# Scores three units ahead, shifts split on GpSimd, and each unit's shifted product ahead of the next scores

## The diff under test

VectorE's `shift_halves` becomes three GpSimd instructions, with the scaled maxima in a tile of their own (MS). TensorE keeps scores three units ahead instead of two, and in each slot issues the shifted product before the scores. The transposed maxima of the first half go to bank PQ instead of PX. The slots of the other work move: `stack`, `keys`, `sums`, `queries_back` and `shift_back` on TensorE, `shift_out`, `normalise` and `stacked_out` on VectorE, two copies on ScalarE. `normalise` multiplies once over 256 columns instead of twice over 128, and GpSimd's addition to X becomes two instructions and comes one stage later.

```diff
--- before.py
+++ after.py
@@ -63,11 +63,12 @@
         QT = [sb(f"QT{i}", [128, JP, G * 128], fp16) for i in range(3)]
         NM = [sb(f"NM{i}", [128, 2, 2, 2, G], fp32) for i in range(2)]
         MP = sb("MP", [128, 2, 2, 2, G], fp16)
+        MS = [sb(f"MS{i}", [128, 2, 2, G], fp32) for i in range(2)]
         MT = [sb(f"MT{i}", [32, 128], fp16) for i in range(2)]
         P = [sb(f"P{i}", [128, KVH, G * 128], fp32) for i in range(2)]
         OS = [sb(f"OS{i}", [128, G * 128], fp32) for i in range(2)]
         RC = [sb(f"RC{i}", [128, G, 4, 2], fp32) for i in range(2)]
-        AO = [sb(f"AO{i}", [128, 2, 4, G, D], fp32) for i in range(2)]
+        AO = [sb(f"AO{i}", [128, G, 4, 2, D], fp32) for i in range(2)]
         ST1 = sb("ST1", [128, B, 6], fp32)
         MV1 = sb("MV1", [128, B, 2], fp32)
         VE1 = sb("VE1", [128, B], fp32)
@@ -145,7 +146,7 @@
         q_ready, hi_ready, lo_ready = sem("q_ready"), sem("hi_ready"), sem("lo_ready")
         qtr_done, qt_ready = sem("qtr_done"), [sem(f"qt_ready{i}") for i in range(2)]
         s_done, max_done = sem("s_done"), sem("max_done")
-        mh_ready, mp_ready, mtr_done, mt_ready = sem("mh_ready"), sem("mp_ready"), sem("mtr_done"), sem("mt_ready")
+        ms_ready, mh_ready, mp_ready, mtr_done, mt_ready = sem("ms_ready"), sem("mh_ready"), sem("mp_ready"), sem("mtr_done"), sem("mt_ready")
         m_ld = [sem(f"m_ld{i}") for i in range(2)]
         t_done, exp_done = sem("t_done"), sem("exp_done")
         pv_done, os_ready, otr_done = sem("pv_done"), sem("os_ready"), sem("otr_done")
@@ -252,8 +253,26 @@
             def add_attention(b):
 
                 pool.wait_ge(ao_ready, b + 1)
-                nc.gpsimd.tensor_tensor(X[:, b, :], X[:, b, :], AO[b % 2][:, :, :, :, :].rearrange(
-                    "p s c g d -> p (s c g d)"), ALU.add).then_inc(x1_ready, 1)
+                for s in range(2):
+                    xs = X[:, b, s * 128:s * 128 + 128].rearrange("p (c g d) -> p c g d", c=4, g=G)
+                    last = nc.gpsimd.tensor_tensor(xs, xs, AO[b % 2][:, :, :, s, :].rearrange("p g c d -> p c g d"),
+                                                   ALU.add)
+                last.then_inc(x1_ready, 1)
+
+            def shift_halves(b, hf):
+
+                pool.wait_ge(max_done, NC * b + 4 * hf + 4)
+                if b or hf:
+                    pool.wait_ge(mtr_done, 2 * b + hf)
+                scaled = MS[hf][:, :, :, :].rearrange("p s a g -> p s (a g)")
+                high = MP[:, :, 0, :, :].rearrange("p s a g -> p s (a g)")
+                nc.gpsimd.tensor_scalar(scaled, NM[b % 2][:, hf, :, :, :].rearrange("p s a g -> p s (a g)"), 1.0 / SHIFT,
+                                        None, ALU.mult).then_inc(ms_ready, 1)
+                pool.wait_ge(ms_ready, 2 * b + hf + 1)
+                nc.gpsimd.tensor_copy(high, scaled).then_inc(mh_ready, 1)
+                pool.wait_ge(mh_ready, 2 * b + hf + 1)
+                nc.gpsimd.tensor_tensor(MP[:, :, 1, :, :].rearrange("p s a g -> p s (a g)"), scaled, high,
+                                        ALU.subtract).then_inc(mp_ready, 1)
 
             inverse_roots(0)
             for r in range(2):
@@ -270,19 +289,25 @@
             nc.gpsimd.memset(va[1][:, :, :, 17 + D:32], 0.0).then_inc(v_ready, 1)
 
             for t in range(-1, B + 1):
+                if has(t, 0):
+                    shift_halves(t, 1)
                 if t in (0, 2, 5):
                     inverse_roots({0: 2, 2: 3, 5: 4}[t])
-                if has(t, -1):
-                    add_attention(t - 1)
+                if has(t, -2):
+                    add_attention(t - 2)
                 if has(t, 3):
                     layer_norm(t + 3, 1 if t + 3 < GB else (t + 3) // GB + 1)
                     high_queries(t + 3)
+                if has(t, 1):
+                    shift_halves(t + 1, 0)
+                if has(t, 3):
                     pool.wait_ge(hi_ready, halves_of(t + 3))
                     low_queries(t + 3, slice(0, QH))
                 if t == B - 2:
                     pool.wait_ge(ve2_ready, 1)
                     nc.gpsimd.tensor_tensor(RS2[:, :], VE2[:, :], HALF[:, 0:GB], ALU.pow).then_inc(rs2_ready, 1)
 
+            add_attention(B - 1)
             for n in range(1, NG):
                 pool.wait_ge(ve2_ready, n + 1)
                 nc.gpsimd.tensor_tensor(RS2[:, :], VE2[:, :], HALF[:, 0:GB], ALU.pow).then_inc(rs2_ready, 1)
@@ -393,10 +418,10 @@
                             act.wait_ge(pv_done, 2 * (t - 2) + c // 4 + 1)
                         nc.scalar.activation(P[t % 2][:, c, :], PT_[c % 2][:, :], ACT.Exp,
                                              scale=SCALE).then_inc(exp_done, 1)
-                    if c == 2 and has(t, -1):
+                    if c == 3 and has(t, -1):
                         act.wait_ge(pv_done, 2 * t)
                         nc.scalar.copy(OS[(t - 1) % 2][:, :], PO[:, :]).then_inc(os_ready, 1)
-                    if c == 3 and has(t, 2):
+                    if c == 1 and has(t, 2):
                         stacked_out(t + 2)
                     if t == -1:
                         if c == 0:
@@ -406,7 +431,7 @@
                             keys_out(c - 3)
                     if t in (0, 1) and c in (1, 6):
                         sign(0, 2 * t + c // 6)
-                    if t == 1 and c == 5:
+                    if t == 1 and c == 3:
                         keys_out(6)
                     if t in (2, 3) and c in (1, 6):
                         sign(1, 2 * (t - 2) + c // 6)
@@ -564,25 +589,11 @@
                 nc.vector.tensor_reduce(NM[b % 2][:, c // 4, c % 2, c // 2 % 2, :], PS_[u % 3][:, :].rearrange(
                     "p (g t) -> p g t", g=G), AX.X, ALU.max, negate=True).then_inc(max_done, 1)
 
-            def shift_halves(b, hf):
-
-                dve.wait_ge(max_done, NC * b + 4 * hf + 4)
-                if b or hf:
-                    dve.wait_ge(mtr_done, 2 * b + hf)
-                nc.vector.tensor_scalar(MP[:, :, 0, :, :].rearrange("p s a g -> p s (a g)"),
-                                        NM[b % 2][:, hf, :, :, :].rearrange("p s a g -> p s (a g)"), 1.0 / SHIFT, None,
-                                        ALU.mult).then_inc(mh_ready, 1)
-                dve.wait_ge(mh_ready, 2 * b + hf + 1)
-                nc.vector.scalar_tensor_tensor(MP[:, :, 1, :, :].rearrange("p s a g -> p s (a g)"),
-                                               NM[b % 2][:, hf, :, :, :].rearrange("p s a g -> p s (a g)"), 1.0 / SHIFT,
-                                               MP[:, :, 0, :, :].rearrange("p s a g -> p s (a g)"), ALU.mult,
-                                               ALU.subtract).then_inc(mp_ready, 1)
-
             def shift_out(b, hf):
                 dve.wait_ge(mtr_done, 2 * b + hf + 1)
                 if b:
                     dve.wait_ge(m_ld[hf], 16 * b)
-                nc.vector.tensor_copy(MT[hf][:, :], PXh[0:32, 0:128]).then_inc(mt_ready, 1)
+                nc.vector.tensor_copy(MT[hf][:, :], (PQh, PXh)[hf][0:32, 0:128]).then_inc(mt_ready, 1)
 
             def stacked_out(b):
 
@@ -601,12 +612,11 @@
                 dve.wait_ge(rc_ready, b + 1)
                 if b >= 2:
                     dve.wait_ge(x1_ready, b)
-                for s in range(2):
-                    last = nc.vector.tensor_tensor(
-                        AO[b % 2][:, s, :, :, :].rearrange("p c g d -> p g c d"), by_head[:, :, :, s, 0:D],
-                        RC[b % 2][:, :, :, s:s + 1].to_broadcast([128, G, 4, D]),
-                        ALU.mult)
-                last.then_inc(ao_ready, 1)
+                nc.vector.tensor_tensor(
+                    AO[b % 2][:, :, :, :, :].rearrange("p g c s d -> p (g c s) d"),
+                    PX[:, :].rearrange("p (h r) -> p h r", r=16)[:, :, 0:D],
+                    RC[b % 2][:, :, :, :].rearrange("p g c (s o) -> p (g c s) o", o=1).to_broadcast([128, QH, D]),
+                    ALU.mult).then_inc(ao_ready, 1)
 
             statistics(0, 0)
             aggregates(0)
@@ -630,18 +640,14 @@
                 for c in range(NC):
                     if has(t, 1):
                         maxima(t + 1, c)
-                    if c == 0 and has(t, 1) and t >= 0:
-                        stacked_out(t + 1)
-                    if c == 2 and has(t, 0):
+                    if c == 1 and has(t, 0):
                         shift_out(t, 1)
-                    if c == 3 and has(t, 1):
-                        shift_halves(t + 1, 0)
-                    if c == 4 and has(t, -1):
+                    if c == 5 and has(t, 1):
+                        shift_out(t + 1, 0)
+                    if c == 6 and has(t, -1):
                         normalise(t - 1)
-                    if c == 6 and has(t, 1):
-                        shift_out(t + 1, 0)
-                    if c == 7 and has(t, 1):
-                        shift_halves(t + 1, 1)
```

(62 more changed lines are left out.)

## The computation

```python
h = layernorm(x)
scores = einsum('bkgsd,bktd->bkgst', qh(h), kh(ctx)) / sqrt(8)   # 8 kv heads x 4 query heads
x = x + tanh(g_xattn[0]) * einsum('bkgst,bktd->bkgsd', softmax(scores), vh(ctx))
hidden = relu(einsum('bsd,hd->bsh', layernorm(x), sign(up_w)) * up_scale)
x = x + tanh(g_ffn[0]) * einsum('bsh,dh->bsd', hidden, sign(down_w)) * down_scale * output_scale
```

## Baseline

| what | value |
|---|---|
| time, median of 3 runs | 241.63 us (241.53 to 241.89) |
| the profiled execution: its own time, its span | 241.86 us, 240.1 us |
| TensorE busy (matmul) | 210.6 us, 88% |
| VectorE busy | 200.2 us, 83% |
| ScalarE busy | 153.1 us, 64% |
| GpSimd busy | 76.4 us, 32% |
| chain that ended last, by engine | PE 42%, DVE 33%, ACT 10%, issue 6%, DMA 5% |
| chain that ended last, first lines | DVE L564 11%, PE L801 8%, PE L773 6%, PE L787 6% |

### Its profile

How to read it: one execution, slowest core, us unless ns; L and a number is a source line. 1 busy time by engine, 2 the same in 40 slices (tenths; PEclk the granted TensorE clock), 3 DMA queues, 4 the chain that set the end, 5 groups by cost and what they waited for, 6 DMA issues and landing times.

```text
span 240.1 us, 4917 instructions
## 1 busy us (share of the span) xinstructions
PE 210.6 (88%) x1809; PEld 114.6 (48%) x1809; DVE 200.2 (83%) x488; ACT 153.1 (64%) x255; POOL 76.4 (32%) x96
## 2 busy tenths in 40 slices
PE   5659899798997999999989899889999999899992
PEld 4436444343442534443544444325366567466561
DVE  7669968989899598889889888999487986968635
ACT  1674737776883557766675776647678476683870
POOL 2495700824527055346436634120140020020000
PEclk9755759999999599999999999989999999999998
DMA  4991000000000000000000000000000200200202
GB/s 117 285 365 46 4 1 4 1 5 1 5 1 4 4 1 3 4 3 4 3 5 1 5 3 5 1 3 5 0 0 3 68 22 0 87 3 1 89 3 87
DMA packets 10616, 7.54 MB, mean 31 GB/s; under 512 B 5088, under 2 KB 10336, under 8 KB 10592
## 3 DMA queue, kind: packets, MB, share of 16 engines
q1 hardware_dynamic: 8832, 6.95, 9.2%
q10 hardware_dynamic: 1760, 0.27, 0.8%
HBM read 4.86 MB, written 2.10 MB: 29 GB/s over the span
## 4 chain that ended last, share of the span: by engine, by line
PE 42%; DVE 33%; ACT 10%; issue 6%; DMA 5%; ACTq 2%; POOL 1%; DVEq 0%
DVE NM L564 11%; PE PO L801 8%; PE PS L773 6%; PE PT L787 6%; PE PS L867 6%; DMA QT<-MT 5%; PE PX L809 4%; ACT P L394 4%; PE PT L953 4%; DVE HP L558 3%; ACT OS L398 2%; DVE YS L720 2%; DVE AO L605 2%; DVE RC L600 2%; DVE ST L524 2%
## 5 line engine op out<-in xcount | busy, mean ns | idle before, releaser
L394 ACT ACTIVATE P<-PT 128x512 f32<-128x512 f32 x128 | 73.7, 600 | 48.1 <-PE PT L787 47.3
L564 DVE TENSOR_REDUCE NM<-PS 128x4 f32<-128x512 f32 x128 | 84.6, 677 | 1.0 <-PE PS L773 1.0
L773 PE MATMUL PS<-KTA,QT 64*128 64x128 bf16 x512 | 45.3, 232 | 6.5 <-DVE NM L564 4.1
L787 PE MATMUL PT<-QT,KTA 64*128 64x512 f16 x128 | 45.6, 399 | 3.0 <-ACT P L394 1.4
L773 PEld LDWEIGHTS PS<-KTA,QT 64*128 64x128 f16 x512 | 26.6, 99 | 44.0 <-issue 29.6
L255 POOL TENSOR_TENSOR X<-X,AO 128x256 f32<-128x256 f32 x16 | 12.1, 756 | 90.4 <-DVE AO L605 90.4
L801 PE MATMUL PO<-P,VA 128*32 128x512 f32 x256 | 36.8, 642 | 0.0
L558 DVE TENSOR_TENSOR HP<-HF,HP 128x512 f16<-128x512 f32 x32 | 22.0, 689 | 14.3 <-ACT HP L368 14.2
L359 ACT ACTIVATE HF<-PS,UN 128x512 f32<-128x512 f32 x32 | 22.1, 689 | 18.0 <-PE PS L867 16.6
L867 PE MATMUL PS<-XT,UT 128*128 128x512 f16 x128 | 31.9, 379 | 0.5 <-DVE XT L554 0.5
L227 POOL TENSOR_TENSOR QS<-Q,QS 128x768 f16<-128x768 f32 (+1 forms) x17 | 26.7, 1574 | 6.0 <-ACT QS L342 4.8
(11 more groups left out here) (108 smaller groups left out, 267.0 us busy)
## 6 DMA issues: line engine op xcount, KB each, us to landing
out<-X SPq DMA_DIRECT2D x16, 128.0 KB, 1.7
X<-in_x SPq DMA_DIRECT2D x3, 512.0 KB, 8.9
UW<-in_L_ffn_up_weight SPq DMA_DIRECT2D x1, 1024.0 KB, 9.3
DW<-in_L_ffn_down_weight SPq DMA_DIRECT2D x1, 1024.0 KB, 10.3
QT<-MT SPq DMA_DIRECT2D x32, 8.0 KB
X<-in_x SPq DMA_DIRECT2D x1, 384.0 KB, 4.8
CTX<-in_ctx SPq DMA_DIRECT2D x1, 384.0 KB, 7.5
X<-in_x ACTq DMA_DIRECT2D x1, 128.0 KB, 2.6
```

The source lines that it names most:

```text
L394: nc.scalar.activation(P[t % 2][:, c, :], PT_[c % 2][:, :], ACT.Exp, scale=SCALE).then_inc(exp_done, 1)
L564: nc.vector.tensor_reduce(NM[b % 2][:, c // 4, c % 2, c // 2 % 2, :], PS_[u % 3][:, :].rearrange("p (g t) -> p g t", g=G), AX.X, ALU.max, ...
L773: last = nc.tensor.matmul(PS_[u % 3][:, g * 128:(g + 1) * 128], QT[b % 3][rows, c // 2, g * 128:(g + 1) * 128], KTA[rows, b, c // 2 * 128: ...
L787: nc.tensor.matmul(PT_[c % 2][:, :], KTA[rows, b, c // 2 * 128:c // 2 * 128 + 128], QT[b % 3][rows, c // 2, :], start=True, stop=True).the ...
```

## A guess before measuring

The prediction took VectorE and TensorE to share the limit in the attention stages. 8 late sequences gain 6.4 us and 5 early ones 4.4 us, so 241.6 - 10.8 = 230.8 us, range 224 to 238 us.

## Timing with the edit

The edit cost 1.9% of the run time.

The changed kernel takes 246.23 us (median of 4 runs, 245.52 to 247.33), the kernel before 241.64 us; the ratio is 1.019 (95% interval 1.015 to 1.024). The change makes the kernel slower by 4.6 us.

A forecast was written before the change was run, and what follows sets the result against it.

The forecast's parts named there:

- the new period of a sequence: Attention stages, late sequences: period falls from 8.40 to 7.6 us, between VectorE's need of 6.95 and TensorE's 7.9 us.
- VectorE as the limit before: Attention stages: VectorE, 93% busy, shares the limit with TensorE; losing line 572 relieves it of 0.88 us a sequence.
- the early term of the sum: First 5 sequences, where VectorE is the fuller engine: each loses its 0.88 us, 4.4 us together.
- the late term: Last 8 sequences of the attention stages: 0.8 us won in each, 6.4 us together.
- The transfer of the maxima leaves the chain: The 1.69 us transfer on the chain should leave it, with scores a unit further ahead and three slots before its user.
- GpSimd has room: GpSimd, busy 6.85 of 12 us, can take six small instructions a sequence.
- The way to the other side: TensorE stands still at shift_back about 1.1 us in 13 sequences, maxima behind GpSimd's queries: about 245 us; slower overall 0.11.
- a lower clock for a fuller TensorE: TensorE, being fuller, is granted a lower clock for longer: a smaller share of the gain lost; no size or chance given.

## Review

### Why the prediction was wrong

**The main cause.** The change is slower because it closes a ring of waits between TensorE and VectorE. Both walk the same eight slots a sequence. In the last of them, slot 7, VectorE (`stacked_out`) first waits for TensorE's transposed queries (0.79 us) to copy them, and takes the first maxima of the next sequence only behind that copy. TensorE's scores, now three units ahead over three banks, need just those maxima, and wait 0.80 us with two more steps behind them, the transposed maxima (`shift_back`) and the next transposes of queries (`stack`). Put back behind the first maxima, with all the rest of the change kept, that single copy let the period of a sequence fall from 8.73 to 7.68 us and the kernel take 232.8 us, 0.950 of the kernel before (0.941 to 0.958), where the whole change took 1.019. With the scores two ahead instead, and the copy left where the change put it, the period was 8.29 us, and in the steady sequences the scores no longer waited for VectorE. Either of the two taken back opens the ring; both taken back at once was not run. The ring is shown for the period of the steady sequences, 2.5 of the 4.8 us by which the profiled span grew. The rest lies outside them, mostly ahead. There the same ring is on the chain already (VectorE's copy at 37.23 us, the maxima at 37.84, the scores at 38.58), but TensorE was also at its lower clock for longer (a granted clock of 0.50 in 12 to 36 us where it was 0.57), and the two were not parted.

**The step that failed** is the new period of a sequence: 7.6 us, taken as lying between the busy times of the two fullest engines, 6.95 us for VectorE and 7.9 us for TensorE. The busy times themselves did fall (VectorE 9.18 us of 12 where it was 11.20, TensorE 9.42 where it was 11.30), but the period rose from 8.38 to 8.73 us, and the term of 0.8 us won in each of 8 late sequences became 0.35 us lost. TensorE's 7.9 us was no need either: with the same work it was busy 9.42 of 12 us, which is 6.9 us a sequence. That the kernel with the one copy put back came to 7.68 us, close to the forecast 7.6, is luck: there VectorE was busy 10.02 and TensorE 10.53 of 12 us, and neither was full. The prediction never followed the new order round once to see which wait closes on which, though the diff shows both halves: `stacked_out` moved into the slot right behind TensorE's `stack`, ahead of the next first maxima, and the wait of the scores moved from the maxima of the slot before to those of the same slot. The Trainium skill ("Perfetto Trace Analysis", section "Identifying the Most-Contended Engine") takes the time spent executing as the way to find the bottleneck engine, with the exception of TensorE's matmuls. Its section "Optimization Strategy" then looks for the gaps on that engine and for what blocks it there. In the trace of the changed kernel the busy time did not point at the limit (VectorE 9.18 and TensorE 9.42 of 12 us), and the gaps of 0.79 and 0.80 us did.

**VectorE as the limit before.** VectorE was busy 93% of the time before, and the prediction let its relief pay in all 13 sequences. With the shifts on GpSimd alone in the old kernel, VectorE fell to 9.44 us of 12, and late sequences still took 8.35 us; that kernel took 235.7 us, 0.952 of the kernel before (0.937 to 0.966). Only the early ones, where VectorE also takes statistics and copies keys, gained: 10.0 to 9.2 us each at full clock, near the 0.88 us that was forecast. That bears on two of the five early sequences, as the clock differs in the later ones. So the early term of the sum (4.4 us for 5 sequences) was about rightly sized for that part of the change, and the late term (6.4 us for 8) did not come from the relief of VectorE.

**The transfer of the maxima leaves the chain.** Right: no DMA is in the chain after, where it had 5%. The reason given, scores a unit further ahead and three slots of room, is not needed for it: with the shifts on GpSimd alone in the old kernel DMA fell to 1% of the chain. It bought no shorter period, in the changed kernel or there.

**GpSimd has room.** Right for the steady sequences: `shift_back` waited 1.0 us in all, three times, for GpSimd. With the shifts back on VectorE and the rest of the change kept, the period stayed at 8.73 us. That kernel took 247.0 us, 1.000 of the kernel before on its chip (0.995 to 1.005), against 1.019 for the whole change on another, so a cost of GpSimd's shifts outside the steady sequences is not ruled out. At the start the first shift stands behind GpSimd's query instructions (the chain that ended last runs through them from 16.66 to 20.17 us). The first exponentials on the chain come 0.35 us later than before (29.03 and 28.68 us), so this is a small part of the 2.9 us that the changed kernel is behind at the first OS copy.

**The way to the other side** was named with nearly the right time (245 us), by luck, as its mechanism was wrong. It had TensorE standing still at `shift_back` for GpSimd; TensorE stood still one step earlier, at the scores, for VectorE. Scores three ahead and behind the shifted product, alone in the old kernel, took 262.2 us, 1.063 of its time (1.053 to 1.074), and there TensorE waited 1.12 us for maxima behind the normalisation. Which of the two, the third unit or the place behind the shifted product, costs more was not separated. The other way that was named, a lower clock for a fuller TensorE, did not come: TensorE was less full, and the mean granted clock of the run was 0.923 where it was 0.925.

**What stays open.** The changed kernel with the scores two ahead had the shorter period (8.29 us) and still took 246.2 us, 1.013 of the kernel before (0.995 to 1.030) and 2.4 us less than the changed kernel on the same chip. In its profile TensorE ran at half rate until about 60 us, in one stretch, where the changed kernel had two, to 36 and from 74 to 84 us. What brings these stretches was not tested.

### What to carry to other kernels

When engines walk a common table of slots, write down for each wait which slot of the other engine it needs, and follow one full round before summing busy times: work moved off a busy engine pays only if the ring that sets the period passes through that work. An instruction that must wait for another engine belongs behind the work that is ready, above all when that work releases the other engine. Working one unit further ahead over the same number of buffers is no more slack by itself: it moves the producer's wait from the consumer's last slot to its present one.

### What the runs showed of the hardware that was not expected

A small VectorE instruction can be stretched by a long GpSimd one. In the kernel before, the scaling of 16 columns (L572) took 0.17 us at the least and 1.54 us at the most; the longest case in the timeline:

```profile
45.06 1.64 POOL L227 TENSOR_TENSOR QS<-Q,QS 128x768 f16<-128x768 f32 x1
...
45.18 1.54 DVE L572 TENSOR_SCALAR MP<-NM 128x16 f16<-128x16 f32 x1
```

It ends at 46.72 us, with GpSimd's instruction (46.70). The Trainium skill ("SBUF — State Buffer", section "Who interferes with whom") says that GpSimd and VectorE share a pair of SBUF ports as an exclusive lock, that tensor_scalar is among the VectorE operations that can take it, and that the second to come is then blocked to the end of the first. The trace agrees by that row. Of the 32 scalings 12 took 0.65 us or more, which explains their mean of 438 ns on the page before beside a median of 176: on GpSimd the same work took 253 to 351 ns in every sequence.

The granted clock that a window reports can mislead. In the changed kernel with the scores two ahead the windows from 20 to 48 us read 1.00, while eight matmuls of sums took 1.86 us there and 0.99 us later. The lengths of the matmuls show the lower of the two levels (1.2 instead of 2.4 GHz), so they are to be read beside it.
